# Recurrent attention and gate layer in fp32 on one core: first slabs split by wait, transposes at the head of the gate layer's rounds, first keys and second scores moved up

### Which function is being tuned?

```python
xn = layernorm(x)                                  # x: 2 x 1024 x 512
q, k, v = xn @ Wq.T, xn @ Wk.T, xn @ Wv.T          # 32 heads, 8 key groups, D = 128; rope on q and k
g = softplus(xn @ Win.T + dt_bias) * -exp(A_log)
# chunks of 128 tokens, per head, G = cumsum(g) within the chunk
y_intra = (q k^T * exp(G_i - G_j), causal) @ (v * dt)
state   = state * exp(G_last) + (k * exp(G_last - G))^T @ (v * dt)
y_inter = (q * exp(G)) @ previous state
y = rmsnorm(y_intra + y_inter) * gnorm * silu(xn @ Wg.T)
s = y @ Wo.T
gate_layer = silu(xn @ kernel + bias + lora(xn) + shared_lora(xn))
out = x + s * gate_layer
```

### What does the change do?

The first gate-layer product waits for each of the four low slabs by itself, where it waited for the last one; the second tile's high and low parts go between the slabs' parts. In each gate-layer round the transposes of the two coming tiles go to the head of PE's list, their high parts to the head of ScalarE's, their low parts between the two `pre_silu` of VectorE's, and `tile_rstd` goes behind the sigmoids. `key_rope` of the first unit goes ahead of `gate_clamp` and of two of four slabs' low parts. In the first group, the high part of step 1's scores goes into step 0, ahead of its gate sigmoid, and the low part ahead of `gated(0)`.

```diff
--- before.py
+++ after.py
@@ -766,8 +766,6 @@
             def gate_layer_kernel(n):
 
                 i = n % CH
-                if n == 0:
-                    pe.wait_ge(w_lo_done, after(KERN - 1))
                 if n in (2, 3):
                     pe.wait_ge(ax_lo, after(n - 2)); pe.wait_ge(p0["logits_sb"], n - 1)
                 if n >= 4:
@@ -776,6 +774,8 @@
                 tok = slice(i * C, (i + 1) * C)
                 bank = gate_bank(n)
                 for kt in range(KT):
+                    if n == 0:
+                        pe.wait_ge(w_lo_done, after(kt))
                     w = slice((SK + kt) * 512, (SK + kt + 1) * 512)
                     mm3(bank[:, :], xh_v[:, kt, tok], xl_v[:, kt, tok], wh[:, w], wl[:, w], kt == 0, False)
 
@@ -805,15 +805,15 @@
             gate_layer_lora(0)
             gate_layer_lora(1)
             for r in range(1, TILES // 2 - 1):
+                for n in (2 * r + 4, 2 * r + 5):
+                    if n < TILES:
+                        x_transpose(n)
                 if r > 1:
                     lora_rows(r)
                 if r == TILES // 2 - 2:
                     lora_rows(r + 1)
                 gate_layer_kernel(2 * r)
                 gate_layer_kernel(2 * r + 1)
-                for n in (2 * r + 4, 2 * r + 5):
-                    if n < TILES:
-                        x_transpose(n)
                 gate_layer_lora(2 * r)
                 gate_layer_lora(2 * r + 1)
 
@@ -999,7 +999,8 @@
                     later = s % CU == 0 and not (first and s == 0)
                     if later:
                         values_hi(U + s // CU, t - 1)
-                    scores_hi(t)
+                    if not (first and s == 1):
+                        scores_hi(t)
                     if later:
                         values_copy(U + s // CU, K + min(s, KEPT) - 1, v_vl)
                     if not (first and s == 0):
@@ -1036,6 +1037,8 @@
                         act.wait_ge(pe_oh, after(T - 1))
                         for k, m in new:
                             w_hi(G, N, m, k)
+                    if first and s == 0:
+                        scores_hi(t + 1)
                     if ahead:
                         gate_sigmoid(t + CU)
                 if last:
@@ -1090,9 +1093,10 @@
             tile_rstd(0)
             tile_rstd(1)
             x_hi(0)
-            x_hi(1)
             for k in range(KERN):
                 w_hi_at(k, k, 16, SK + k)
+                if k == 0:
+                    x_hi(1)
             tile_rstd(2)
             tile_rstd(3)
             shared_hi()
@@ -1111,18 +1115,18 @@
             act.wait_ge(rest_in, 16)
             f(ones_r[:, :], ones, ACT.Copy).then_inc(ones_done, 1)
             for r in range(1, TILES // 2 - 1):
+                coming = [n for n in (2 * r + 4, 2 * r + 5) if n < TILES]
+                for n in coming:
+                    x_hi(n)
                 if r > 1:
                     rows_hi(r)
                 if r == TILES // 2 - 2:
                     rows_hi(r + 1)
-                coming = [n for n in (2 * r + 4, 2 * r + 5) if n < TILES]
+                tile_sigmoid(2 * r - 2)
+                tile_sigmoid(2 * r - 1)
                 for n in coming:
                     if n + 2 < TILES:
                         tile_rstd(n + 2)
-                tile_sigmoid(2 * r - 2)
-                tile_sigmoid(2 * r - 1)
-                for n in coming:
-                    x_hi(n)
                 if 4 <= r <= 5:
                     act.wait_ge(ax_pe, after(LB - 1))
                     for m, k in order[2 * r - 8:2 * r - 6][:2 if r == 4 else 1]:
@@ -1359,11 +1363,12 @@
                     decayed_scores(t, s)
                     if s % CU == 0:
                         values_lo(U + s // CU, 0)
-                    if s % CU == 0:
+                    early = s % CU == 0 or (first and s == 1)
+                    if early:
                         scores_lo(t)
                     if not (first and s == 0):
                         gated(t - 1, pY)
-                    if s % CU > 0:
+                    if not early:
                         scores_lo(t)
                     if s < KEPT:
                         weighted_values(K + s, s, U + s // CU)
@@ -1466,9 +1471,10 @@
             statistics(1)
             normalise(1)
             x_lo(0)
-            x_lo(1)
             for k in range(KERN):
                 w_lo(k, k, SK + k)
+                if k == 1:
+                    x_lo(1)
             statistics(2)
             statistics(3)
             mixture(0)
@@ -1492,20 +1498,20 @@
             normalise(7)
             lora_lo(1)
             for r in range(1, TILES // 2 - 1):
+                coming = [n for n in (2 * r + 4, 2 * r + 5) if n < TILES]
+                following = [n + 2 for n in coming if n + 2 < TILES]
                 pre_silu(2 * r - 2)
+                for n in coming:
+                    x_lo(n)
                 pre_silu(2 * r - 1)
                 if r > 1:
                     rows_lo(r)
                 if r == TILES // 2 - 2:
                     rows_lo(r + 1)
-                coming = [n for n in (2 * r + 4, 2 * r + 5) if n < TILES]
-                following = [n + 2 for n in coming if n + 2 < TILES]
                 for n in following:
                     statistics(n)
                 for n in following:
                     normalise(n)
-                for n in coming:
-                    x_lo(n)
             dve.wait_ge(ln_xn, after(TILES - 1))
             nc.vector.memset(acc[:, (CH - 1) * 512:CH * 512], 0.0)
             order = prologue_order()
@@ -1547,11 +1553,13 @@
                                     ).then_inc(p0["neg_cum"], 1)
             dve.wait_ge(w_lo_done, after(KERN + 5))
             dve.wait_ge(gnc_in, 16)
-            for m_, k in order[6:10]:
+            for m_, k in order[6:8]:
                 w_lo(KERN + m_, m_ % RING, k)
+            key_rope(0, 0)
             dve.wait_ge(gl_g, after(TILES - 2))
             gate_clamp(0)
-            key_rope(0, 0)
+            for m_, k in order[8:10]:
+                w_lo(KERN + m_, m_ % RING, k)
 
             dve.wait_ge(p0["last"], 1); dve.wait_ge(p0["chunk_decay"], 1)
             tt(rest, pY[:, :], k_cum, ALU.subtract).then_inc(p0["rest"], 1)
```

### What did one profiled run look like?

One profiled execution on the slowest core, in us unless ns is written; L12 is line 12 of the kernel. 1 busy time (PEld: TensorE's weight loads), 2 busy tenths in 40 slices (PEclk: granted clock), 3 DMA queues, 4 the chain that ended last, 5 costly groups with the idle time before them and its releaser, 6 DMA issues.

```text
span 1826.5 us, 29974 instructions
## 1 busy us (share of the span) xinstructions
PE 1788.1 (98%) x8389; PEld 1470.1 (80%) x8389; DVE 1429.4 (78%) x2675; ACT 1249.4 (68%) x2425; POOL 1364.3 (75%) x1071
## 2 busy tenths in 40 slices
PE   7889999999999999999999999999999999999997
PEld 5767888888888888888888888888888888888885
DVE  5676888778777878787788887877787787778787
ACT  4565776677676767676676667767766776767665
POOL 3246878788787878777788878778787887878785
PEclk9999999999999999999999999999999999999999
DMA  7233222122222213132444322222221222222133
GB/s 263 93 104 87 69 77 84 56 84 76 81 80 60 89 49 106 52 92 69 144 156 136 102 64 82 82 75 71 72 87 51 87 73 86 75 63 86 52 104 121
DMA packets 88767, 161.68 MB, mean 89 GB/s; under 512 B 9616, under 2 KB 10976, under 8 KB 88704
## 3 DMA queue, kind: packets, MB, share of 16 engines
q1 hardware_dynamic: 87984, 159.16, 28.2%
q0 software_dynamic: 720, 1.77, 0.4%
HBM read 147.78 MB, written 13.11 MB: 88 GB/s over the span
## 4 chain that ended last, share of the span: by engine, by line
PE 91%; DVE 3%; ACT 2%; issue 1%; DMA 1%; POOL 1%; SPq 0%; DVEq 0%; ACTq 0%
PE pO L540 20%; PE pG L540 19%; PE pQ L540 19%; PE pY L540 10%; PE pK L540 10%; PE pS L540 5%; PE pC L540 4%; PE pZ L540 3%; PE pK L612 1%; PE pK L599 1%; DMA raw<-wstream 1%; ACT yw L866 0%; DVE small L1409 0%; ACT sg L866 0%; DVE wl L1187 0%
## 5 line engine op out<-in xcount | busy, mean ns | idle before, releaser
L540 PE MATMUL pO<-wh,yq 128*128 128x512 f32 (+1 forms) x1021 | 343.2, 397 | 0.9 <-issue 0.9
L1199 DVE SCALAR_TENSOR_TENSOR pS<-pS,scal,gb 128x128 f32<-128x128 f32 x512 | 145.0, 352 | 184.7 <-PE pS L540 140.8
L1612 POOL TENSOR_TENSOR yw<-yw,s 128x512 f32<-128x512 f32 x128 | 165.6, 1294 | 165.0 <-ACT yw L866 164.5
L1627 POOL TENSOR_TENSOR wl<-raw,wh 128x512 fp32r<-128x512 f32 x214 | 286.0, 1357 | 1.8 <-ACT wh L866 1.8
L1617 POOL TENSOR_TENSOR yq<-yw,yq 128x512 fp32r<-128x512 f32 x127 | 194.2, 1529 | 102.5 <-ACT yq L866 99.2
L540 PEld LDWEIGHTS pO<-wh,yq 128*128 128x128 f32 (+1 forms) x1021 | 192.4, 188 | 47.4 <-issue 2.1
L540 PE MATMUL pG<-xh,wh 128*128 128x512 f32 (+1 forms) x516 | 212.9, 413 | 0.0
L1598 POOL TENSOR_TENSOR q<-tq,tr 128x512 f32<-128x512 f32 x128 | 173.0, 1351 | 50.6 <-DVE tr L1241 50.6
L540 PE MATMUL pG<-xh,wl 128*128 128x512 f32 (+1 forms) x516 | 203.1, 394 | 0.0
L540 PE MATMUL pQ<-xh,wh 128*128 128x512 f32 (+1 forms) x516 | 201.7, 391 | 0.0
L1608 POOL TENSOR_TENSOR qe<-q,gb 128x512 f32<-128x512 f32 x128 | 198.2, 1548 | 4.6
(11 more groups left out here) (272 smaller groups left out, 4624.2 us busy)
## 6 DMA issues: line engine op xcount, KB each, us to landing
raw<-wstream SPq DMA_DIRECT2D x224, 256.0 KB, 5.2
gb<-decay_rows SPq DMA_DIRECT2D x128, 256.0 KB, 3.8
gb<-decay_exps SPq DMA_DIRECT2D x128, 256.0 KB, 4.8
acc<-x SPq DMA_DIRECT2D x16, 256.0 KB, 8.6
fg<-gate_layer SPq DMA_DIRECT2D x12, 256.0 KB, 5.2
fx<-x SPq DMA_DIRECT2D x12, 256.0 KB, 6.1
out<-fg SPq DMA_DIRECT2D x12, 256.0 KB, 2.0
x_hi<-xh SPq DMA_DIRECT2D x2, 1024.0 KB, 5.9
```

Source lines behind the costliest of these rows:

```text
L540: return nc.tensor.matmul(o, l, r, start=start, stop=stop)
L1199: last = stt(out=pS[:, c], in0=pS[:, c], scalar=scal_v[:, DT, s, h:h + 1], in1=dec[:, c], op0=ALU.mult, op1=ALU.mult)
L1612: tt(heads(yw[:, :]), heads(yw[:, :]), chunk_of(s_v, s), ALU.mult).then_inc(g_t, 1)
L1627: tt(slab(wl, k), part(raw, slot), slab(wh, k).bitcast(F32), ALU.subtract).then_inc(w_lo_done, 1)
```

### How fast was the old version?

| | |
|---|---|
| median of 3 runs | 1829.33 us (1828.5 to 1829.54) |
| the profiled execution | 1828.79 us, span 1826.5 us, mean granted clock 0.995 |
| TensorE (PE) busy | 1788.1 us (98%) |
| VectorE (DVE) busy | 1429.4 us (78%) |
| ScalarE (ACT) busy | 1249.4 us (68%) |
| GpSimd (POOL) busy | 1364.3 us (75%) |
| chain that ended last | PE 91%, DVE 3%, ACT 2%, issue 1%, DMA 1%, POOL 1% |

### What happened to the run time?

About level: a run takes 0.15% less time than it did.

| | |
|---|---|
| the changed kernel, median of 22 runs | 1827.49 us (1824.64 to 1832.76) |
| the kernel before, beside it, median of 22 runs | 1829.70 us (1827.99 to 1832.32) |
| ratio | 0.9985, 95% interval 0.9979 to 0.9991 |
| the profiled execution | 1826.5 us, span 1824.2 us, mean granted clock 0.993 |

The change makes the kernel faster by 0.15%, about 2.7 us by the ratio. 7.5 us had been forecast, with a range that ended at 1827 us.

What follows compares the result with a forecast made beforehand. PE was taken to bound the kernel nearly everywhere. Head and rounds together 4.5 us, early key rope and early scores 1.5 us each, sum to 7.5 us, hence 1821.8 us, range 1817 to 1827 us.

Steps and rivals of the forecast that it cites:

- the head: First gate-layer product: with one wait per low slab PE starts about 3.5 us earlier, of which 2.5 us is kept.
- the gate layer's rounds: Gate-layer rounds: from about 10.9 us to 9.3 to 10 us over some four rounds, 4 to 6 us before new waits.
- early key rope: First keys' transposes: rope ahead of two low slabs and the clamp removes most of a 1.78 us wait, booked 1.5 us.
- early scores: Step 1's attention: scores moved earlier remove part of PE's 3.12 us wait, booked 1.5 us.
- new waits: First two gate-layer rounds: 3 us and up to 5 us, taking back those rounds' possible gain and most of the head's.

### Why was the prediction wrong?

The forecast was 7.5 us faster (1821.8 us); the kernel became 2.2 us faster by the medians (1829.70 to 1827.49 us, ratio 0.9985, interval 0.9979 to 0.9991), and 3.3 us in a second set (1830.28 to 1827.03 us). Of the four terms of the forecast two held, the head and the gate layer's rounds with 4.5 us together. The two that failed are the early key rope and the early scores, 1.5 us each.

**Main cause.** The early key rope, booked as a gain of 1.5 us, is a loss. The forecast took the 1.78 us that PE waited at the keys' transposes for time that could be had. It was not on the path that sets the time. PE's next product, the first values, waits for the keys' low part at the end of a list of VectorE that holds the same operations in either order: low parts of slabs, clamp, rope, the rest of the decay sum, the state weights behind ScalarE's exponential, the second queries' rope, the keys' low part. Moving the keys' rope inside that list brings the keys' transposes forward and leaves the end of the list where it was. The chain that ended last, in the trace of the kernel before (start, us, what), already passes by the list and not by the transposes:

```profile
130.81 1.88 DVE wl L1187 x3
132.69 0.60 DVE gcb L1279
133.29 0.54 DVE kr L1256
...
139.85 0.70 DVE knl L1187
140.55 0.14 issue
140.69 2.96 PE pK L540 x12
```

In the changed kernel PE reached the transposes 7.17 us before the old kernel and the values' product only 5.15 us before it: two waits of 1.78 and 0.60 us had become one of 2.67 us.

What it cost was measured in three ways. With the rope alone put back behind the low parts of four slabs and the clamp, the kernel took 1824.94 us beside 1830.22 us of the kernel before, 5.3 us less (ratio 0.9972, interval 0.9962 to 0.9982). The whole change gave 2.2 and 3.3 us. The two kernels were not timed beside each other, so they are compared by their ratios to the kernel before: 0.9972 against 0.9985 and 0.9982 is 1.8 to 2.4 us, with intervals whose ends just overlap. In the traces, PE took 17.38 to 17.40 us from the transposes of the decay sums to those of the first values in all four profiles with the late rope, and 19.12, 18.06, 19.69 and 17.98 us in the four with the early rope and the same list: 0.6 to 2.3 us more. And with the low parts of the last two slabs moved behind the keys' low part, which takes work out of the list, PE's wait fell to 1.17 us and the kernel took 1824.42 us (ratio 0.9966, interval 0.9954 to 0.9978).

The end of the list even moved back by 0.1 to 0.64 us. GpSimd's add of the keys now falls on two of the slabs' subtractions, which took 1.89 us beside it, where another pair of the same list took 1.28 us. This agrees with the Trainium skill, "GPSIMD Engine Reference", section "Specifications", by which GpSimd shares its SBUF interfaces with VectorE and contends with its instructions that read two operands from SBUF, as these do.

**The clock behind the long wait** makes up the rest in some executions, and its share on average is not settled. In the first profile of the changed kernel the 12 matmuls of the values' product took 4.43 us from the first's start to the next product's, with a granted clock of 0.61 in that stretch. In the kernel with the rope put back they took 2.80 us at a clock of 1.00. The fall to half is between the two levels, 2.4 and 1.2 GHz, that the Trainium skill names in "TensorE: Matmul & The Clock Gate", section "What's actually happening": 0.43 us from one slow matmul to the next agree with it, against 0.23 us. With the scores put back, the early rope kept, the profile has such a slow stretch too, behind a wait of 2.98 us. But a second profile of the changed kernel had a wait of 2.98 us there and no slow matmul. Ten added matmuls in the place of the wait moved the median by 0.4 us, within the noise. The slow stretch was worth 1.6 us in each of the two profiles that had it, of the three with the long wait.

**The early scores** of step 1, whose high and low part were moved ahead of the gate's sigmoid and of `gated(0)`, were booked at 1.5 us, with the argument that the output product behind the attention still waits for the gated values. The step overlooked a nearer wait: the attention itself writes the bank that `gated(0)` reads, `pe.wait_ge(*free)` with `(v_yg, after(t - 1))`. VectorE in the kernel before (`gated(0)`, then the low part of the scores), VectorE in the changed kernel (`gated(0)`), and ScalarE in the changed kernel (the high part, then the sigmoid):

```profile
173.38 0.75 DVE L1273 SCALAR_TENSOR_TENSOR yw<-pY,gnc,yw 128x512 f32<-128x512 f32 x1 [4.58 <-POOL yw L1612]
174.04 0.68 DVE L1187 TENSOR_TENSOR decl<-pS,dech 128x512 fp32r<-128x512 f32 x1
```

```profile
170.33 0.75 DVE L1277 SCALAR_TENSOR_TENSOR yw<-pY,gnc,yw 128x512 f32<-128x512 f32 x1 [3.73 <-POOL yw L1620]
```

```profile
165.28 0.60 ACT L866 ACTIVATE dech<-pS 128x512 fp32r<-128x512 f32 x1
165.77 0.62 ACT L866 ACTIVATE sg<-gcb 128x512 f32<-128x512 f32 x1
```

In the kernel before, the low part of the scores started 0.7 us after `gated(0)`, so at most 0.7 us could be had. PE still waits 3.11 us there, now released by `yw`, the gated values, and no longer by `decl`, the low part. The 0.7 us were paid back too: the high part of the scores, 0.60 us on ScalarE, stands ahead of the gate's sigmoid and the norm, and so `gated(0)` is 3.05 us earlier than before where ScalarE's copy of two slabs ahead of it is 3.78 us earlier. The chain that ended last passes there in the changed kernel: VectorE's decayed scores, the high part at 165.28 us, then the sigmoid and the norm. Step 2's attention then has a new wait of 0.57 us. With the scores alone put back `gated(0)` was 3.54 us earlier where that copy was 3.56 us earlier, and the time was 1826.33 us, against 1827.03 us of the changed kernel beside it: not the loss of 1.5 us that the prediction implied, and too small a difference to call a gain.

**The head**, one wait for each low slab in place of one for the last, was right. It was booked with 2.5 us of an earlier start by 3.5 us; PE started at 9.08 us for 12.88 us, and was 2.0 to 3.5 us ahead at the next transposes in the profiles that had this part. Alone it gave 1827.47 us, ratio 0.9983, which is 3.1 us (1.6 to 4.8).

**The gate layer's rounds**, with the coming tiles' transposes and high parts at the head of the lists, were read rightly: new waits of 3 us and up to 5 us in the first two rounds, then rounds of 9.3 to 10 us in the place of 10.9. The waits were 2.95 or 2.96 us and 2.67 to 3.76 us, then the rounds took 9.5 us. Head and rounds together had been booked at 4.5 us, and at the end of the rounds PE was 4.2 to 6.3 us ahead in the six profiles that had both. Each alone gave 3.1 us and 4.2 us by the ratios, more in sum than booked. That the new waits would eat most of the head's gain may have been too dark, but intervals of 1.6 to 4.8 and 2.6 to 6.0 us don't settle it.

In sum, by the traces of the whole change: head and rounds brought PE 5.2 and 4.3 us ahead to the transposes of the decay sums, as booked. From there to the values' transposes the early rope took back 1.7 and 0.7 us where a gain of 1.5 us was booked. From those to the steps the early scores took back about 0.5 us where 1.5 us was booked. That leaves the 3.1 to 3.2 us of lead that PE carries into the steps, where its stages keep the same pace to the last group (in the first profile 3.06 us at first, 2.91 us at the last values' transposes; the spans differ by 2.3 us).

### What carries over to other kernels?

An instruction moved forward in a list gains only if the next thing that the bound engine needs is moved too: follow the chain to that engine's next two waits, and add up everything that the other engine must do before the second one. If the list up to there holds the same work, the first wait moves into the second. The chain that ended last, in the trace of the kernel before, tells whether a wait is on the path: PE's 1.78 us at the keys' transposes was not. Before booking an operand that is ready sooner, read all semaphores of its consumer, the one that frees the output bank included.

### What did the runs show of the hardware?

- The granted clock does not answer to a wait's length in the same way each time: behind 2.67 us of idle PE the matmuls ran at 0.43 us each in one execution, behind 2.98 us at 0.23 us in another, and behind 2.98 us with a slow stretch from 137.3 us on in a third. Behind the wait of 2.8 to 3.1 us at step 1, six of the nine profiles took about 10.4 us from the attention to the next keys' transposes, and three, with slow matmuls, 12.0 to 13.1 us. With the rounds alone changed, a profile whose clock was at 0.66 between 170 and 180 us lost 2.3 us at step 1. One profile's lead at a stage is thus good to 1 or 2 us, and parts of this size want the medians.
- Two of VectorE's subtractions with both operands in SBUF took 1.89 us with GpSimd's add beside them and 1.28 us without it. A VectorE operation with one source took 1.56 us where it started 0.01 us behind such an add (124.42 and 124.41 us), which kept its 1.29 us. In the kernel before, where it started 0.02 us ahead of the add, it kept its 0.43 us and the add took 1.55 us:

```profile
128.76 0.43 DVE L1546 TENSOR_SCALAR scal_all<-gb 128x512 f32<-128x512 f32 x1 [1.40 <-ACT gb L866]
```

```profile
128.78 1.55 POOL L1598 TENSOR_TENSOR q<-tq,tr 128x512 f32<-128x512 f32 x1
```
